# Final combination of a mixture-of-experts layer: three expert results weighted on ScalarE, four load buffers, VectorE's steps reordered

**Profiler page.** How to read it: one execution, slowest core, us unless ns; L and a number is a source line. 1 busy time by engine, 2 the same in 40 slices (tenths; PEclk the granted TensorE clock), 3 DMA queues, 4 the chain that set the end, 5 groups by cost and what they waited for, 6 DMA issues and landing times. The chain is left out here.

```text
span 3493.3 us, 63823 instructions
## 1 busy us (share of the span) xinstructions
PE 2881.6 (82%) x17851; PEld 2249.4 (64%) x17946; DVE 2445.8 (70%) x4773; ACT 1919.1 (55%) x4808; POOL 1784.8 (51%) x1502
## 2 busy tenths in 40 slices
PE   6899989889889999957777777777776389999975
PEld 4666666666678888846555555555554289999961
DVE  3666665666624334349999999999999667777767
ACT  3655565665644444447666666656665145555543
POOL 1111111111135435448899999898999534444431
PEclk9999898999999999979899999888998699999997
DMA  8222222332000000023333323333433422222235
GB/s 237 82 81 81 80 83 63 88 92 81 1 1 1 0 0 0 0 110 126 141 119 139 149 116 140 147 119 116 154 133 116 138 72 62 63 65 63 64 99 178
DMA packets 261188, 314.17 MB, mean 90 GB/s; under 512 B 23519, under 2 KB 230507, under 8 KB 252816
## 3 DMA queue, kind: packets, MB, share of 16 engines
q1 hardware_dynamic: 244240, 278.90, 24.1%
q0 software_dynamic: 16896, 34.64, 2.9%
HBM read 192.80 MB, written 113.31 MB: 88 GB/s over the span
## 5 line engine op out<-in xcount | busy, mean ns | idle before, releaser
L890 PE MATMUL ps<-arena,cst 128*128 128x256 f32 x2048 | 569.4, 427 | 238.0 <-DVE arena L1531 237.3
L890 PEld LDWEIGHTS ps<-arena,cst 128*128 128x128 f32 x2048 | 416.4, 211 | 373.9 <-DVE arena L1531 314.8
L2013 POOL TENSOR_TENSOR arena<-arena 128x1024 f32<-128x1024 f32 x256 | 598.5, 2360 | 25.7 <-DVE ps L1521 17.8
L1521 DVE TENSOR_TENSOR_SCAN ps<-ps,arena 128x1024 f32<-128x1024 f32 x256 | 585.5, 2287 | 24.4 <-POOL arena L2013 22.2
L1302 ACT ACTIVATE arena<-ps,arena 128x128 f32<-128x128 f32 x1088 | 311.6, 370 | 320.0 <-PE ps L1006 320.0
L2102 POOL DMA_INDIRECT results<-arena x272 | 272.4, 1001 | 317.0 <-DVE arena L1809 192.0
L1241 ACT ACTIVATE ps<-arena 128x255 f32<-128x255 f32 x1024 | 426.1, 462 | 0.8
L1909 POOL TENSOR_TENSOR qT<-arena 128x512 fp32r<-128x512 f32 x64 | 81.5, 1274 | 584.7 <-ACT arena L1071 584.7
L1077 ACT ACTIVATE arena<-ps,arena 128x128 f32<-128x128 f32 (+1 forms) x1024 | 347.2, 429 | 20.9 <-DVE arena L1357 20.9
L1006 PE MATMUL ps<-arena 128*128 128x128 f32 x2176 | 294.1, 278 | 40.4 <-DVE arena L1785 38.6
L1357 DVE TENSOR_REDUCE arena<-ps 128x4 f32<-128x512 f32 (+1 forms) x256 | 245.0, 957 | 114.8 <-PE ps L677 106.0
(11 more groups left out here) (211 smaller groups left out, 5471.1 us busy)
## 6 DMA issues: line engine op xcount, KB each, us to landing
arena<-bc_rows SPq DMA_DIRECT2D x64, 2048.0 KB, 7.9
gathered<-arena SPq DMA_DIRECT2D x130, 544.0 KB, 6.4
arena<-gathered SPq DMA_DIRECT2D x272, 68.0 KB
arena<-results SPq DMA_DIRECT2D x16, 1024.0 KB, 5.6
results<-arena POOLq DMA_INDIRECT x272
arena<-L_attn_x SPq DMA_DIRECT2D x32, 128.0 KB, 2.1
x_tok<-arena SPq DMA_DIRECT2D x32, 128.0 KB, 2.0
late<-x_tok SPq DMA_DIRECT2D x16, 256.0 KB, 2.7
```

Of the source, the lines that this page charges most:

```text
L890: last = nc.tensor.matmul(y_ps[h], ident, hc[q % RING_OUT][:, s, :], start=False, stop=quad == QUADS - 1 and s == SG - 1)
L1521: nc.vector.tensor_tensor_scan(dA_ps[q % 2].rearrange("p s l -> p (s l)"), dA_ps[q % 2].rearrange("p s l -> p (s l)"), dBu[q % RING_IN].re ...
L2013: nc.gpsimd.tensor_tensor(dBu[q % RING_IN], b_all[j][:, SG * quad:SG * (quad + 1), :], du_s[:, h, :].unsqueeze(1).to_broadcast([P, SG, SEQ ...
```

**Timings so far.**

| what | value |
|---|---|
| time, median of 3 runs | 3487.33 us (3486.54 to 3487.39) |
| the profiled execution's own time / its span | 3495.14 us / 3493.3 us |
| busy over the whole span: PE, DVE, ACT, POOL | 82%, 70%, 55%, 51% |
| first load of results issued | 3380.69 us |
| first statistics of the last stage | 3393.77 us |
| last statistics / end of the span | 3485.98 us / 3493.3 us |
| stage from 3376 us on: busy PE, DVE, ACT, POOL | 63.4, 75.0, 39.2, 21.5 of 118 us |
| load of one chunk, 1024 KB, issue to landing | 5.6 us (median) |
| store of one chunk, 256 KB, issue to landing | 5.7 us (median) |
| rate of the DMA engines in the stage | 156 to 225 GB/s, at a share of 0.48 to 0.76 |
| granted TensorE clock in the stage, 15 us stretches | 0.73 to 0.89 |

**Reference program.**

```python
topv, topi = jax.lax.top_k(logits, TOP_K)            # TOP_K = 4 of 16 experts
w = jax.nn.softmax(topv, axis=-1)
...
sel = jnp.take_along_axis(exp_out, topi[..., None], axis=2)
fused = jnp.sum(w[..., None] * sel, axis=2)          # the final combination
...
x = _layernorm(x + fused)                            # 32 x 256 tokens of 128 numbers
```

**Modification.** ACT scales three results instead of two, and PE adds three scaled results and DVE's sum, so that DVE accumulates one result only. The results are loaded into four buffers instead of two. DVE's order becomes statistics(c-1), accumulate(c), normalise(c-1). The loops of SP, ACT and DVE go by four chunks; PE's and POOL's loops are the same, PE with one more product per chunk.

```diff
-SCALED = 2
+SCALED, AHEAD = 3, 4
...
-        y_k = [carve(TPC, TOP, D) for _ in range(2)]
+        y_k = [carve(TPC, TOP, D) for _ in range(AHEAD)]
...
-            for j in range(2):
+            for j in range(AHEAD):
                 load_results(j, j)
...
             def load_next(c, j):
                 wait_apart(sp, acc_step, TPC * (TOP - SCALED) * (c + 1))
                 wait_apart(sp, scaled, SCALED * TPC * (c + 1))
-                load_results(c + 2, j)
+                load_results(c + AHEAD, j)
...
             load_next(0, 0)
-            load_next(1, 1)
-            with sp.Fori(1, CHUNKS // 2 - 1) as cp:
-                for j in range(2):
-                    load_next(2 * cp + j, j)
-                    store(2 * cp + j - 2, j)
-            for c in range(CHUNKS - 4, CHUNKS):
+            with sp.Fori(0, CHUNKS // AHEAD - 2) as cq:
+                for j in range(1, AHEAD + 1):
+                    load_next(AHEAD * cq + j, j % AHEAD)
+                    store(AHEAD * cq + j - 1, (j - 1) % 2)
+            for c in range(CHUNKS - 2 * AHEAD + 1, CHUNKS - AHEAD):
+                load_next(c, c % AHEAD)
+                store(c - 1, (c - 1) % 2)
+            for c in range(CHUNKS - AHEAD - 1, CHUNKS):
                 store(c, c % 2)
...
-            with act.Fori(0, CHUNKS // 2) as cp:
-                for j in range(2):
-                    c = 2 * cp + j
-                    act.wait_ge(yk_loaded[j], 16 * (cp + 1))
+            with act.Fori(0, CHUNKS // AHEAD) as cq:
+                for j in range(AHEAD):
+                    c = AHEAD * cq + j
+                    act.wait_ge(yk_loaded[j], 16 * (cq + 1))
                     act.wait_ge(z_full, c + 1)
                     for k in range(SCALED):
                         for i in range(TPC):
...
-            def accumulate(c, j, load):
-                dve.wait_ge(yk_loaded[j], 16 * load)
+            def accumulate(c, j4, load):
+                j = j4 % 2
+                dve.wait_ge(yk_loaded[j4], 16 * load)
                 dve.wait_ge(z_full, c + 1)
...
+            def step_of(c, j4, load, stores):
+
+                statistics(c - 1, (j4 + 1) % 2)
+                accumulate(c, j4, load)
+                normalise(c - 1, (j4 + 1) % 2, stores)
+
             accumulate(0, 0, 1)
-            accumulate(1, 1, 1)
-            statistics(0, 0)
-            with dve.Fori(1, CHUNKS // 2) as cp:
-                normalise(2 * cp - 2, 0, cp)
-                accumulate(2 * cp, 0, cp + 1)
-                statistics(2 * cp - 1, 1)
-                normalise(2 * cp - 1, 1, cp)
-                accumulate(2 * cp + 1, 1, cp + 1)
-                statistics(2 * cp, 0)
-            normalise(CHUNKS - 2, 0, CHUNKS // 2)
+            with dve.Fori(0, CHUNKS // AHEAD - 1) as cq:
+                for j in range(1, AHEAD + 1):
+                    step_of(AHEAD * cq + j, j % AHEAD, cq + 1 + j // AHEAD, 2 * cq + 1 + (j - 1) // 2)
+            for c in range(CHUNKS - AHEAD + 1, CHUNKS):
+                step_of(c, c % AHEAD, c // AHEAD + 1, (c - 1) // 2 + 1)
             statistics(CHUNKS - 1, 1)
             normalise(CHUNKS - 1, 1, CHUNKS // 2)
```

More of the change, by code:

```diff
@@ L418, in post_ln_stack @@
         y_sent = [sem(f"results_sent{j}") for j in range(QUAD)]
-        yk_loaded = [sem(f"results_loaded{j}") for j in range(2)]
+        yk_loaded = [sem(f"results_loaded{j}") for j in range(AHEAD)]
         acc_step = sem("combined_steps")
@@ L1315, in experts_act @@
                         for i in range(TPC):
-                            nc.scalar.activation(y_scaled[j][:, k, i, :], y_k[j][:, i, TOP - SCALED + k, :], ACT.Copy,
+                            nc.scalar.activation(y_scaled[j % 2][:, k, i, :], y_k[j][:, i, TOP - SCALED + k, :], ACT.Copy,
                                                  scale=gate_v[:, bass.ds(TOP * (TPC * c + i) + TOP - SCALED + k, 1)]
@@ L1851, in accumulate @@
                             dve.wait_ge(acc_step, TPC * KEPT * c + TPC * (k - 1) + i + 1)
-                        nc.vector.scalar_tensor_tensor(z[j][:, i, :], y_k[j][:, i, k, :],
+                        nc.vector.scalar_tensor_tensor(z[j][:, i, :], y_k[j4][:, i, k, :],
                                                        gate_v[:, bass.ds(TOP * (TPC * c + i) + k, 1)], before,
```

**Estimate beforehand.** DVE's serial loop was taken to bound the last stage: 15 periods shortened from 6.2 to 4.25 us give 29 us, less about 3 at the start and 1 to 2 for jitter, a gain of 25 us: 3462 us, range 3457 to 3474.

**After the run.** Run time went down by 0.75%.

The changed kernel takes 3465.74 us (median of 13 runs, 3435.09 to 3482.74); the kernel before took 3487.39 us beside it (13 runs, 3474.35 to 3505.58). The ratio is 0.9925, 95% interval 0.9898 to 0.9952: faster by 0.75%, about 26 us by the ratio and 21.7 us by the medians.

What follows compares the result with a forecast made beforehand.

Steps and rivals of the forecast that it cites:

- they hide the landing: Last stage, loads: the four load buffers hide the landing of 5.6 us; loads and stores need 300 GB/s in 4.25 us.
- The chain of 4.11 us: Last stage, DVE: statistics to end of normalisation, 4.11 us, is what stays of a 6.21 us loop.
- ScalarE's 12 instructions: Last stage, ACT: its time per chunk goes from 2.45 to about 3.7 us and must fit in the step.
- keep the full clock: Last stage, PE: idle under 1 us keeps full clock; products 2.85 us, last two 1.13 us, just inside 4.11 us.
- The strongest way to a slower kernel: PE stays at half clock and bounds the stage at 7.3 us a chunk, 3504 us; chance of slower 0.03.
- The start: First chunk of last stage: four more ACT instructions and two more half-clock PE passes give back about 3 us.
- Fifteen steps each shorter by 1.95 us: Last stage: 15 periods, each shorter by 6.2 - 4.25 us, give 29 us.
- 1 to 2 us for jitter: Last stage: jitter from the balance of PE, DMA and DVE costs 1 to 2 us more.
- 4.25: Last stage, step after the change: the 4.11 us chain with the loop's jitter, some 4.25 us.

**Why the gain came, and which terms were off.**

The forecast was 3462 us; measured were 3465.74 us, and a last stage shorter by 24.1 us. The times of parts below are read from one trace of each kernel; a step is the time from one chunk's statistics to the next one's.

**Main cause.** In the last stage VectorE's serial chain sets the pace: statistics, GpSimd's reciprocal root, normalisation, about 4.1 us a chunk. Before, 2.1 us of accumulation stood behind it, while VectorE idled 1.40 us for the root in each chunk. The change moves the accumulation into that idle time and halves it, so that it fits: the mean step falls from 6.15 to 4.35 us. With VectorE's old order put back, the 1.40 us came back and the stage took 99.0 us instead of 88.5. With two results on VectorE again it took 95.5 us, since 2.1 us do not fit into 1.4.

**The buffers are a condition, not a gain.** The forecast gave them half a sentence: they hide the landing. With two of them the changed kernel's stage took 115.9 us, more than the 112.6 us of the kernel before; four of them alone on the old kernel gave 112.0 us. The buffer of chunk c is free only once VectorE has accumulated it, and that now happens some 3 us after the statistics of chunk c-1. With two buffers, the load of chunk c+2, ScalarE's weighting and the sum on PE (TensorE) took 14.8 us up to its statistics, some 1.7 us of it because PE ran part of its sum below the full clock; two buffers allow 9.2 us at the pace of the chain. Four allow two steps more, 9.2 + 2 x 4.1 = 17.4 us, and with four the loads landed in 7.7 us (median), ScalarE took 3.61 and PE 2.84 and 1.02 us, 15.2 us together, an estimate that leaves out the hand-overs. Before, the accumulation ended right at the statistics and three steps were about 18.8 us long, so two buffers were enough. The Trainium skill, "Trainium Kernel Development and Optimization", Best Practices, advises to double-buffer so that transfers overlap with work. Here the measurement decides: at 115.9 us against 88.5, two buffers are too few once a step is 4.1 us.

How much a part is worth depends on the others:

| order of VectorE | results on ScalarE | load buffers | stage, us | first to last statistics, us |
|---|---|---|---|---|
| old | 2 | 2 (before) | 112.6 | 92.2 |
| old | 2 | 4 | 112.0 | 91.8 |
| old | 3 | 4 | 99.0 | 77.1 |
| new | 2 | 2 | 106.8 | 86.3 |
| new | 2 | 4 | 95.5 | 75.4 |
| new | 3 | 2 | 115.9 | 94.0 |
| new | 3 | 4 (after) | 88.5 | 65.2 |

With four buffers the third result on ScalarE brings 13.0 us under the old order and 7.0 under the new one, and the new order 16.5 us without the third result and 10.5 with it. The serial chain gives both: the work that the order hides need not be taken away, and the other way round. The third result alone, under the old order and with two buffers, was not run. Whole executions go the same way as these stages: beside a kernel before of 3481.11 us, the kernels of the third, fourth and fifth row were faster by 6.4, 7.8 and 18.3 us and that of the sixth slower by 4.8; their stages are 13.6, 5.8 and 17.1 us shorter and 3.3 us longer than that of the first row.

**Steps that held.** The chain of 4.11 us, read before the change as the distance from a statistics to the end of the normalisation, is the step of every stretch without store waits (4.10 to 4.11 us after the loads had ended, 4.08 us with four output buffers). ScalarE's 12 instructions, forecast at 3.7 us, took 3.61. PE was forecast to keep the full clock, since its idle would be under 1 us: the idle is 0.4 to 0.9 us in most chunks, 1.48 at most, the granted clock 1.00 (2.4 GHz), and the six product instructions of a chunk take 2.84 us. It was close: PE ends 0.5 us ahead of the statistics in a step of 4.36 us and 0.3 us ahead in a step of 4.1. The strongest way to a slower kernel, PE at half clock (1.2 GHz), did not come; it shows with two load buffers, where PE had idled 5.32 us and the six instructions took 5.48 us. The better clock was a condition for a step of 4.1 us, but it is no source of the gain: before the change VectorE waited for PE once, at the start, and with the old order put back the clock was 1.00 too and the stage 99.0 us.

The start was forecast to lose 3 us, by four more ScalarE instructions and two more product instructions at half clock, and it lost 2.9. The two causes are there, but the exact hit is partly luck: from the first load to the first statistics this trace has 16.0 us, while three other kernels that weight three results on ScalarE have 14.5 to 14.8 and the four that weight two have 12.8 to 13.2. In those three PE was back at the full clock for its last instructions before the statistics; in this trace its last two still took 1.48 us instead of 1.02.

**Steps that were mis-sized.** Fifteen steps each shorter by 1.95 us were to give 29 us, less 1 to 2 us for jitter. They gave 27.0. First, there were 14 full steps before, of 6.29 us in the mean; the last was 4.10 us already, as no accumulation is left in it. That is 0.8 us of the sum (15 steps of 6.2 are 93.0, measured were 92.2). Second, the step after is 4.35 us, not 4.25. That is 1.5 us over the fifteen steps, which the 1 to 2 us allowed for, but the reason given, jitter of the balance of PE, DMA and VectorE, was too vague. It is one wait: the normalisation needs its output buffer back, two chunks later, from a store issued just behind a load of 1024 KB while the DMA engines are 0.94 to 0.96 busy. One row of the kernel after shows it:

```profile
3410.35 0.39 SPq L620 DMA_DIRECT2D out<-arena  x1
...
3418.27 1.36 DVE L1872 TENSOR_SCALAR arena<-ps,mv,rstd 128x128 f32<-128x128 f32 x4 [1.28 <-DMA out<-arena]
```

The store of 256 KB went out at 3410.35 us, 1.3 us behind a load, and was waited for until 3418.27. With four output buffers the step fell to 4.12 us and 3.4 us of the steps went.

What makes a store slow shows in two kernels with the same step of 6.2 us and the same transfers. Over 60 us with loads the share of the DMA engines is 0.63 in the one and 0.67 in the other. In the kernel before, each store is issued 0.6 to 0.8 us behind a load, and stores landed in 5.7 us (median). With four load buffers alone on the kernel before it is issued some 4.1 us behind a load, and stores landed in 2.2 us, as those after the last load do. From the issue of the load, the store has landed after 6.3 to 6.4 us both times. After the change it is issued 1.2 to 2.5 us behind, and stores landed in 6.4 us (median) and loads in 7.7. The Trainium skill, "DMA: Bandwidth & Descriptors", Queues, rings and completion order, says that an issuing engine's descriptors are consumed in ring order on each DMA engine. By that rule a store queues behind the load issued before it. The traces agree, by the 5.7 us against 2.2.

**Left open.** With two results on VectorE and four buffers the steps are 4.9 to 5.05 us, but 4.71 for the last three chunks. The 0.2 to 0.3 us lie between the aggregation and the second block of accumulation, and the shorter form comes only in chunks that the code writes out behind its loop: with two load buffers, where only the last accumulation is written out, that one alone starts 0.30 us after the aggregation and the others 0.51 us or more. Which instructions of the loop take the time does not show in the profile.

**What to carry to other kernels.**

Look for idle time inside the bounding engine's own loop, here 1.40 us for a small result from another engine, and put independent work of at most that length into it. Then walk the loop of each buffer again, from the instruction that frees it through load and helpers to its next use, and count how many steps it may span: shortening the step or freeing the buffer later can turn a depth that was enough into the bound. Do it for output buffers as well: a store issued right behind a large load landed in 5.7 us here, one issued 4.1 us behind it in 2.2.

**What was unexpected of the hardware.**

A change in the last 3% of the kernel is hard to see in whole executions: the same instructions ahead of the stage ended anywhere from 3353.2 to 3380.7 us in the eight traces of this study, while the full steps of the stage before the change, past the first, stay within 6.19 to 6.39 us. Why the earlier part varies was not examined; the granted clock of the whole program went from 0.925 to 0.941 over the runs of the changed kernel, and the slowest and the fastest run had the lowest and the highest.
